# Edge sums of a graph layer: destinations as rows, messages split in two float32r parts

## The diff under test

- `agg` holds destinations as partitions: `[128, 49, 256]`. The one-hot matrix is now the stationary operand and the messages (256 wide) the moving one.
- The one-hot holds only 0 and 1, and the four of a batch are made by one VectorE instruction. The edge weight goes into the message: ScalarE writes its high float32r part (scaled by the weight), VectorE the low part, both two batches ahead. TensorE multiplies both parts.
- The rows of a sum no longer start at the smallest destination of the batch, read at run time, but at a constant: pairs of batches share one window of 128 rows, which moves by 64 rows from pair to pair. Two batches are summed in one bank, and one add (or two, where the window straddles two tiles) follows each pair.
- The mix is made with tokens as rows, its bias by two products of one row, and added into `agg`; the transposes back are gone. The residual x is loaded for two tiles at a time; `agg` takes the place of `acc`.
- The norm of the residual (`norm_tile`) goes from VectorE to ScalarE.

```diff
-SLOTS, HOTS = 4, 3
+SLOTS, HOTS, HIGHS, LOOK = 4, 3, 3, 2
 # PE
 def sum_batch(b):
-    e.wait_ge(s_gather[b % SLOTS], 16 * CHUNKS * (b // SLOTS + 1))
+    e.wait_ge(s_msg_low, b + 1)
     e.wait_ge(s_onehot, b + 1)
-    if b >= 2:
-        e.wait_ge(s_add_batch, b - 1)
-    for h in range(KH):
-        for j in range(CHUNKS):
-            m = e.matmul(bank[b % 2][:, h * P:(h + 1) * P], msg[:, b % SLOTS, j, h * P:(h + 1) * P],
-                         onehot[:, b % HOTS, j, :], start=j == 0, stop=j == CHUNKS - 1)
+    i = PAIR_OF[b]
+    first, last = b == 0 or b % 2 == 1, b % 2 == 0 or b == BATCHES - 1
+    if first and i >= 2:
+        e.wait_ge(s_add_pair, i - 1)
+    for j in range(CHUNKS):
+        e.matmul(bank[i % 2][:, 0:D], onehot[:, b % HOTS, j, :], msg_high[:, b % HIGHS, j, :],
+                 start=first and j == 0, stop=False)
+        m = e.matmul(bank[i % 2][:, 0:D], onehot[:, b % HOTS, j, :], msg_low[:, b % SLOTS, j, :],
+                     start=False, stop=last and j == CHUNKS - 1)
     m.then_inc(s_sum_batch, 1)
 # VectorE
 def one_hot(b):
-    for j in range(CHUNKS):
-        m = e.tensor_scalar(onehot[:, b % HOTS, j, :], iota[:, :], offT[:, j, b:b + 1], nrmT[:, j, b:b + 1],
-                            ALU.is_equal, ALU.mult)
-    m.then_inc(s_onehot, 1)
+    e.tensor_tensor(onehot[:, b % HOTS, :, :], iota[:, :].unsqueeze(1).to_broadcast([P, CHUNKS, P]),
+                    offT[:, :, b:b + 1].to_broadcast([P, CHUNKS, P]), ALU.is_equal).then_inc(s_onehot, 1)
+def low_messages(b):
+    for j in range(CHUNKS):
+        if j % 2 == 0:
+            e.wait_ge(s_msg_high, 2 * b + j // 2 + 1)
+        m = e.scalar_tensor_tensor(msg_low[:, b % SLOTS, j, :], msg[:, b % SLOTS, j, :], nrmT[:, j, b:b + 1],
+                                   raw(msg_high[:, b % HIGHS, j, :]), ALU.mult, ALU.subtract)
+    m.then_inc(s_msg_low, 1)
-def add_batch(b):
...
+def add_pair(i):
+    e.wait_ge(s_sum_batch, min(2 * i + 1, BATCHES))
...
+    t, row = divmod(ROW0[i], P)
+    spans = [(0, P, t)] if row == 0 else [(row, P, t), (0, row, t + 1)]
+    for r0, r1, t_ in spans:
+        if t_ < TILES:
+            m = e.tensor_tensor(agg[r0:r1, t_, :], agg[r0:r1, t_, :], bank[i % 2][r0:r1, 0:D], ALU.add)
+    m.then_inc(s_add_pair, 1)
 # ScalarE
+def high_messages(b):
+    e.wait_ge(s_gather[b % SLOTS], 16 * CHUNKS * (b // SLOTS + 1))
+    if b >= HIGHS:
+        e.wait_ge(s_sum_batch, b - HIGHS + 1)
+    for j in range(CHUNKS):
+        m = e.activation(msg_high[:, b % HIGHS, j, :], msg[:, b % SLOTS, j, :], ACT.Copy, scale=nrmT[:, j, b:b + 1])
+        if j % 2:
+            m.then_inc(s_msg_high, 1)
 # every engine, at step ("batch", b): one_hot, low_messages and high_messages work on batch b + LOOK,
 # sum_batch on b; the gather (GpSimd) is issued for b + SLOTS once batch b is summed, as before
```

More of the change, by code:

```diff
@@ L18 @@
 BATCH = CHUNKS * P
-WINDOW = P
 GROUP = 4
@@ L79, in gps_layer @@
     BATCHES = -(-E // BATCH)
+    STEP = 2 * BATCH * N // E
+    PAIR_OF = [(b + 1) // 2 for b in range(BATCHES)]
+    ROW0 = [STEP * max(0, i - 1) for i in range(PAIR_OF[-1] + 1)]
     TAIL = E - (BATCHES - 1) * BATCH
@@ L83, in gps_layer @@
     assert D == 2 * P and D % P == 0 and BLOCK[0] <= P and E % BATCH and R * D % BANK == 0
+    assert BATCHES % 2 == 0 and STEP == 64 and E * STEP == 2 * BATCH * N
     NB = R * D // BANK
     PER = BANK // D
-    AGG = TILES * P + WINDOW
     PX = BANK // D
@@ L100, in group_count, with mix_rows, mix_count @@
     def group_count(g):
-        return 16 * sum(parts_of(i) for i in range(g % 2, g + 1, 2))
-    order, closed, opened_to = [], [], 0
+        return 16 * sum(parts_of(i) for i in range(g + 1))
+    MIXES = [(g, p) for g in range(GROUPS) for p in range(-(-SIZE[g] // 2))]
+    def mix_rows(g, p):
+        first, last = START[g] + 2 * p, START[g] + min(2 * p + 2, SIZE[g])
+        whole = min(last, N // P)
+        return [(first, whole)] * (whole > first) + [(whole, last)] * (whole < last)
+    def mix_count(m):
+        return 16 * sum(len(mix_rows(*i)) for i in MIXES[:m + 1])
+    order, placed = [], 0
     def batches_to(n):
-        for b in range(len(closed), min(n, BATCHES)):
-            closed.append(START[opened_to] * P)
+        nonlocal placed
+        for b in range(placed, min(n, BATCHES)):
             order.append(("batch", b))
+        placed = max(placed, min(n, BATCHES))
     def more(n=1):
-        batches_to(len(closed) + n)
+        batches_to(placed + n)
     def enough(g):
-        return BATCHES if START[g + 1] == TILES else -(-START[g + 1] * P * E // N // BATCH) + LAG
+        return min([b for b in range(BATCHES) if ROW0[PAIR_OF[b]] >= START[g + 1] * P] + [BATCHES])
     def ready(g, i):
-        nonlocal opened_to
         if i == 0:
             batches_to(enough(g))
-            opened_to = g + 1
             order.append(("mix", g, 0))
-        elif i == 1:
-            order.append(("mix_back", g, 0))
-        elif i == 2:
+        elif i == 3 and SIZE[g] > 2:
             order.append(("mix", g, 1))
-        elif i == 3:
-            order.append(("mix_back", g, 1))
         elif i == 4:
@@ L160, in gps_layer @@
     order += [("up", 0, 0), ("weigh", 0, 0)]
-    first = len(closed)
+    first = placed
     places = 2 * ((GROUPS - 2) * X + 1)
@@ L192, in gps_layer @@
         order.append(("store", g))
[L193 to L199, removed]
+    assert placed == BATCHES
+    misc_use, turn_use, mix_use, y_use = {}, {}, {}, {}
+    last_pair = {}
+    n_pair = 0
     for s in order:
-        if s[0] in ("mix", "mix_back", "turn_norm", "route", "turn_choice"):
+        if s[0] in ("mix", "turn_norm", "route", "turn_choice"):
             misc_use[s] = len(misc_use)
@@ L209, in gps_layer @@
         if s[0] == "batch":
-            n_batch = s[1] + 1
-            mixes_done[s[1]] = n_mix
+            n_pair = PAIR_OF[s[1] + 1] if s[1] + 1 < BATCHES else len(ROW0)
         if s[0] == "mix":
[L213 to L218, removed]
+            mix_use[s] = len(mix_use)
+            last_pair[s] = n_pair
     turns_before = {}
@@ L263, in gps_layer @@
         idxG = sb("idxG", [P, CHUNKS], I32)
-        parts = Arena(sb("parts", [P, 28848], F32R), 28848)
+        parts = Arena(sb("parts", [P, 26400], F32R), 26400)
         w_p = parts.carve(2, KH, R * D)
@@ L278, in gps_layer @@
         route_p = parts.carve(KH, 2, X)
-        parts.at = piece_at
-        piece_p = parts.carve(2, 2, BANK)
+        bout_p = parts.carve(2, D)
+        one_p = parts.carve(P)
+        with nc.sbuf_tensor("piece_parts", [P, 2, 2, BANK], F32R) as piece_p:
+            pass
+        with nc.sbuf_tensor("squares", [P, VK], F32) as sq_t:
+            pass
+        sq = sq_t[:, :]
+        mixes = Arena(sb("mix_parts", [P, 2048], F32R), 2048)
+        mix_p = mixes.carve(2, KH, D)
+        xnT_g = mixes.carve(2, KH, 2 * P)
         parts.at = 0
@@ L285, in gps_layer @@
         h_p = parts.carve(2, 2, KH, GROUP * P)
-        plain = Arena(sb("plain", [P, 23000], F32), 23000)
+        PLAIN = 23904
+        AGG = TILES * D
+        MSG = SLOTS * CHUNKS * D
+        HOT = HIGHS * CHUNKS * D + HOTS * CHUNKS * P
+        REST = PLAIN - AGG - MSG - HOT
+        with nc.sbuf_tensor("plain", [P, PLAIN], F32) as held:
+            plain = Arena(held, PLAIN)
+        agg = sb("agg", [P, TILES, D])
+        with nc.sbuf_tensor("msg", [P, SLOTS, CHUNKS, D], F32) as msg:
+            pass
+        msg_low = sb("msg_low", [P, SLOTS, CHUNKS, D], F32R)
+        msg_high = sb("msg_high", [P, HIGHS, CHUNKS, D], F32R)
+        onehot = sb("onehot", [P, HOTS, CHUNKS, P], F32R)
+        rest = Arena(sb("rest", [P, REST]), REST)
+        onehot_g = msg[:, 1, :, 0:P]
         stage = plain.carve(2, R, D)
@@ L320, in gps_layer @@
[L320 to L324, removed]
+        ones1 = plain.carve(P)[0:1]
+        hs = rest.carve(6, 2 * INNER // HEAD)
+        rest_at = rest.at
+        v_s = rest.carve(2, INNER)
+        k_s = rest.carve(2, INNER)
+        rest.at = rest_at
+        bd = rest.carve(PAIRS, P)
+        fold = rest.carve(PAIRS, D)
+        wout_s = rest.carve(PAIRS, D)
@@ L325, in gps_layer @@
+        parts.at = 2 * KH * R * D
+        wqT = raw(parts.carve(PAIRS, D))
         dstL = msg[:, SLOTS - 1, :, :].rearrange("p j o -> p (j o)")[:, 0:CHUNKS * BATCHES].rearrange(
             "p (j b) -> p j b", j=CHUNKS)
[L327 to L340, removed]
+        rest.at = rest_at
+        x_in = rest.carve(2, D)
+        x3 = rest.carve(2, D)
+        g_s = rest.carve(KH, GROUP * P)
+        stB = rest.carve(GROUP, 8)
+        mvB = rest.carve(GROUP, 2)
+        sdB = rest.carve(4, GROUP)
+        lgB = rest.carve(3, GROUP, X)
@@ L342, in gps_layer @@
+        topB = rest.carve(GROUP, 8)
+        smB = rest.carve(8, GROUP)
+        wB = rest.carve(2, GROUP, 2)
+        combB = rest.carve(2, 2, GROUP, X)
         gate_rows, router_rows = small_rows[0:R, 0, 0:D], small_rows[0:X, 0, D:2 * D]
```

(130 more changed lines are left out.)

160 lines of the change are left out of this document (56 added, 104 removed).

## What the kernel has to compute

```python
xn = layernorm(x)                                   # x: 6250 nodes x 256, float32
# edges: 100000, sorted by destination
msg = einsum('nf,rfo->rno', xn, weight)[rel, src] * norm * sigmoid(gate[rel, src])
agg = relu(segment_sum(msg, dst, 6250))             # one row of 256 per node
k, v = inst_norm(k), inst_norm(v)                   # linear attention, 8 heads of 64
mix = (q @ (k^T v) / n) @ w_out + b_out
x = x + agg + mix
x = x + moe(layernorm(x))                           # 8 experts, top 2, gelu, 256 -> 256 -> 256
...
```

## Baseline

| | |
|---|---|
| median of 3 runs | 1892.97 us (1891.42 to 1894.31) |
| the profiled execution | 1895.05 us, span 1892.8 us |
| TensorE busy | 1796.8 us, 95% |
| VectorE busy | 1176.3 us, 62% |
| ScalarE busy | 772.4 us, 41% |
| GpSimd busy | 778.5 us, 41% |
| chain that ended last | TensorE 86%, VectorE 6%, GpSimd 2% |

### Its profile

The page is one execution under the profiler, slowest core; times in us unless marked ns, Lnnn a source line. Parts: engine busy times, 40 slices in busy tenths (PEclk is TensorE's granted clock), DMA queues, the critical chain, the costliest instruction groups (busy, mean ns, idle before and its releaser), DMA issues.

```text
span 1892.8 us, 30569 instructions
## 1 busy us (share of the span) xinstructions
PE 1796.8 (95%) x11137; PEld 1606.9 (85%) x11137; DVE 1176.3 (62%) x3496; ACT 772.4 (41%) x1428; POOL 778.5 (41%) x812
## 2 busy tenths in 40 slices
PE   5999999999999899999699999999999999999988
PEld 4887888888887699998598988989898888989988
DVE  5555554444443666767557767677686776767754
ACT  4545556555554433332133333334233342432443
POOL 2000000000000467667776666666566666567600
PEclk8999999999999899999899999999999999999999
DMA  6555777655555664454433342433334333343400
GB/s 209 227 220 215 278 295 283 241 218 221 217 223 207 254 233 141 142 148 134 126 120 112 101 128 85 131 109 107 120 89 130 108 107 109 93 116 114 112 17 17
DMA packets 113913, 296.04 MB, mean 156 GB/s; under 512 B 18120, under 2 KB 73792, under 8 KB 104420
## 3 DMA queue, kind: packets, MB, share of 16 engines
q1 hardware_dynamic: 75236, 189.63, 27.3%
q0 software_dynamic: 38528, 104.46, 19.1%
HBM read 162.70 MB, written 131.32 MB: 155 GB/s over the span
## 4 chain that ended last, share of the span: by engine, by line
PE 86%; DVE 6%; issue 2%; POOL 2%; DMA 1%; SPq 1%; ACT 1%; DVEq 0%; ACTq 0%
PE bank L51 22%; PE bank L53 21%; PE bank L52 21%; PE bank L1337 16%; PE bank L1326 2%; POOL plain L585 2%; PE bank L1402 1%; DVE plain L951 1%; PE bank L1230 1%; SPq L479 1%; PE bank L1442 1%; PE bank L1205 1%; DVE plain L984 1%; PE bank L1383 1%; PE bank L1392 0%
## 5 line engine op out<-in xcount | busy, mean ns | idle before, releaser
L585 POOL DMA_INDIRECT plain<-messages,idxT x784 | 767.8, 979 | 1014.7 <-issue 845.2
L51 PE MATMUL bank<-parts 128*128 128x512 f32 (+2 forms) x2232 | 814.1, 365 | 39.4 <-DVE plain L984 21.1
L53 PE MATMUL bank<-parts 128*128 128x512 f32 (+2 forms) x2232 | 787.5, 353 | 0.0
L52 PE MATMUL bank<-parts 128*128 128x512 f32 (+2 forms) x2232 | 786.6, 352 | 0.0
L51 PEld LDWEIGHTS bank<-parts 128*128 128x128 f32 x2232 | 427.1, 191 | 94.0 <-issue 44.7
L53 PEld LDWEIGHTS bank<-parts 128*128 128x128 f32 x2232 | 425.6, 191 | 55.2
L52 PEld LDWEIGHTS bank<-parts 128*128 128x128 f32 x2232 | 427.0, 191 | 46.4
L1337 PE MATMUL bank<-plain 128*128 128x128 f32 x3136 | 392.5, 280 | 22.1 <-DMA plain<-messages,idxT 18.4
L1337 PEld LDWEIGHTS bank<-plain 128*128 128x128 f32 x3136 | 377.7, 196 | 28.5 <-DMA plain<-messages,idxT 20.6
L1156 ACT ACTIVATE plain<-bank,small 128x512 f32<-128x512 f32 (+1 forms) x208 | 135.0, 662 | 389.5 <-PE bank L53 370.3
L658 DVE TENSOR_SCALAR plain<-bank,plain 128x256 f32<-128x256 f32 x392 | 171.0, 478 | 163.5 <-PE bank L53 110.3
(11 more groups left out here) (150 smaller groups left out, 987.0 us busy)
## 6 DMA issues: line engine op xcount, KB each, us to landing
messages<-plain SPq DMA_DIRECT2D x49, 2048.0 KB, 6.9
parts<-xnT_scratch SPq DMA_DIRECT2D x20, 1024.0 KB, 5.4
xnT_scratch<-parts SPq DMA_DIRECT2D x98, 128.0 KB, 3.2
plain<-messages,idxT POOLq DMA_INDIRECT x784, 2.8
w_parts<-parts SPq DMA_DIRECT2D x32, 256.0 KB, 2.4
parts<-w_parts SPq DMA_DIRECT2D x4, 2048.0 KB, 20.5
plain<-in_x SPq DMA_DIRECT2D x48, 128.0 KB, 7.1
plain<-in_x SPq DMA_DIRECT2D x10, 512.0 KB, 4.4
```

What stands on the lines that cost most here:

```text
L51: e.matmul(out, left(0), right(0), start=start, stop=False)
L52: e.matmul(out, left(0), right(1), start=False, stop=False)
L53: return e.matmul(out, left(1), right(0), start=False, stop=stop)
L585: e.indirect_dma_start(msg[:, b % SLOTS, j, :], None, table_rows, bass.IndirectOffsetOnAxis(idxT[:, j, b:b + 1], 0)).then_inc(s_gather[b % ...
```

## Timing with the edit

Run time went up by 3.0%.

The changed kernel takes 1948.77 us (median of 8 runs, 1944.0 to 1952.71) where the kernel before took 1891.77 us beside it (8 runs): a ratio of 1.030, 95% interval 1.0284 to 1.0316. It is slower by 57 us; forecast was 1845 us, with a range of 1785 to 1905. The profiled execution has a span of 1938.8 us against 1892.8.

What follows compares the result with a forecast made beforehand. TensorE was taken as the bound, with VectorE passing it after the change; VectorE's work plus waits made each 200 us 185 to 193, saving 30 to 65 us over some 830 us of experts: 1845 us, range 1785 to 1905.

Steps and rivals of the forecast that it cites:

- What TensorE would gain: Expert stage: a batch's products fall from 1.95 us to 0.96, so TensorE loses about 32 us of 195 per 200.
- What VectorE would get: Expert stage: a batch costs VectorE 2.68 us instead of 1.56, taking it from 143 to about 178 us per 200.
- It was to pass TensorE: Expert stage: VectorE, at about 178 us less a few for the norms, becomes busier than TensorE at 163.
- The step that failed is the one from work to time: Expert stage: 8 to 15 us of waits inside VectorE's order are added, and 200 us become 185 to 193.
- The rival that the prediction named at 1925 us: Two batches of lead make ScalarE and VectorE wait for gathers, ending near 1925 us; slower in all had 0.24.
- No gain in the keys-and-values stage: Keys-and-values stage: VectorE goes from 70 to 90 of 100 us; no gain, perhaps a few us lost.

## Looking back

### Why the prediction was wrong

The main cause of the slower time is VectorE's new work of splitting the messages: four low parts (what is left of a message beside its high float32r part) of 0.42 us in each of 196 batches, 327 us, put in one fixed order with its work for the experts. Without them, with TensorE's products, ScalarE's copies and the gathers kept, the kernel took 1846.8 us, 102 us less than with them and 45 less than the kernel before.

- What TensorE would gain was oversized. It was to lose 32 us of every 200 in the expert stage, and a batch was to fall from 1.95 us to 0.96. The eight products of a batch do start 0.12 us apart at a granted clock of 1.00. But over nine groups of the experts (a group is four tiles of 128 nodes) with the same work, TensorE's busy time fell from 683 to 638 us, 13 us of every 200. Some 35 of the 638 are the lower clock, an estimate from the 70 us in which TensorE worked at 1.2 GHz; without them it would be 23 of every 200.
- What VectorE would get was sized rightly: 2.68 us were forecast for a batch, 2.66 were measured (0.68 for the comparison, 1.67 for the low parts, 0.31 for the adds). For what took 200 us before, VectorE was to be busy about 178 us, less a few, and was busy 172. It was to pass TensorE with that, and did not: TensorE was busy 181, its lower clock included.
- The step that failed is the one from work to time: "Adding 8 to 15 us of waits inside VectorE's order, the 200 us become 185 to 193". The nine groups took 706 us before and 735 after, so the 200 us became 208: VectorE's 172 us of work and 36 us of waits, where 8 to 15 were forecast. A group was to take 73 to 76 us and took 81.6, for 78.5 before. The prediction took the busiest engine, added a little, and called that the pace. But VectorE hands work to TensorE (the low parts, the split of the experts' hidden values, the banks it frees) and takes work from it and from ScalarE (the mix, the sums, the high parts) at fixed places of one order. When TensorE was the one full engine, the others waited for it and it seldom waited for them, 23 us in the nine groups. With VectorE at 83% and TensorE at 87% each is late for the other in turn: TensorE waited 96 us for VectorE, and VectorE 59 us for TensorE and 58 for ScalarE. The chain of work that ended last shows it: TensorE had 88% of it in this stage before and 37% after, VectorE 30%, GpSimd 14%.
- That this is VectorE's time and no accident of the gathers was shown twice: with no gathers at all a group still took 79.6 us, and with no gathers a shorter instruction for the low part, 100 us less busy in all, took another 55 us off the span, 28 of them between the first and the last group.
- The rival that the prediction named at 1925 us, gathers with two batches of lead instead of four, is real and smaller; that 1925 is nearer to the measured 1948.8 than the forecast is no proof of it. All gathers left out took 41 us off the changed kernel's span, and left it at 1899.3 us, still no gain. The kernel before, with two slots instead of four, and so two batches of lead, lost 73 us. Of those 41 us 16 lie between the last keys and values and the first routing (the choice of experts for the first group): 72.6 us against 59.8 before, 56.2 without gathers, and 72.6 again without the low parts, so this loss is the gathers'. The prediction had no term for this stretch by itself. The lead cannot simply be moved back: with the split one batch ahead instead of two the kernel took 1986.9 us, and TensorE waited 156 us for the low parts where it had waited 22. More slots might give both; that was not tried.
- No gain in the keys-and-values stage was forecast, and there was next to none: it ended 4 us sooner, with VectorE at 92 of 100 us. Two limits lie close together there: the gathers' issue has 77% of the chain that ended last in this stage, but without gathers it ended only 2 us sooner still, and with a shorter low part as well another 22.
- The 41 us of gathers and the 102 us of low parts overlap and do not add up, since fewer low parts also let gathers issue sooner. What the lower clock cost in time stays open: it stretched TensorE's work by an estimated 35 us in nine groups that lost 28, it came with TensorE's waits, and no run held it up apart from them. Without the low parts the mean granted clock of the stage was 0.98 for 0.94, so some of the 102 us may be the clock's. Nor was any run made of the change's other parts (the mix with tokens as rows, the norm on ScalarE) by themselves.

### What to carry to other kernels

Moving work from a full engine to one with room need not pay, even where no engine comes out full: here 1.1 us more on VectorE for 1.0 us less on TensorE, in each batch, lost time although VectorE's price was right. When two engines that hand work to each other in a fixed order both near 85%, count their waits for each other from the trace as terms of the sum, and don't take the busier one's work as the pace. And a stage put between a load and its use takes its lead out of the buffers that the load had: price it by running the old kernel with fewer buffers.

### What the runs showed of the hardware

A gather's issue on GpSimd took 0.95 us when VectorE was idle (48 gathers of the changed kernel), and was stretched by runs of VectorE instructions that read two tiles of SBUF: 165 gathers with none of these beside them took 947 ns on average and 1032 at most, the other 619 took 1143 on average. The timeline of the changed kernel, GpSimd and then VectorE:

```profile
1062.92 3.91 POOL L614 DMA_INDIRECT msg<-messages,idxT  x1 [0.30 <-issue]
```

```profile
1062.54 0.68 DVE L823 TENSOR_TENSOR onehot<-iota,offT 128x512 fp32r<-128x512 f32 x1
1063.14 1.66 DVE L830 SCALAR_TENSOR_TENSOR msg_low<-msg,nrmT,msg_high 128x256 fp32r<-128x256 f32 x4
1064.73 1.28 DVE L644 TENSOR_TENSOR parts<-rest,parts 128x512 fp32r<-128x512 f32 x2
```

The gather began inside a run of seven such instructions, which ended at 1066.01, and was done at 1066.83, 0.82 us later. The mean over all gathers rose from 979 to 1101 ns, 96 us of GpSimd's time. The Trainium skill, page "SBUF — State Buffer", section "Who interferes with whom", says that a VectorE instruction with two SBUF inputs contends with a GpSimd instruction that reads SBUF. Section "Terms" of the same page of the Trainium skill says that the port pair they share is held for the full instruction while the loser fully blocks. This trace agrees (a gather reads its indices, `idxT`, from SBUF), and shows a gather held up not by one instruction but by a whole run. With the low part made by an instruction that reads one tile the mean was 1032 ns. Gathers that had mostly that instruction beside them took 1070 ns on average, but 103 that had nothing else beside them 965, so most of that stretch came from its neighbours.
